# A chunked state-space scan with experts: scan steps of 1024 elements in place in PSUM, C by broadcasting DMA, the second half tile by tile

### Which function is being tuned?

```python
def step(h, inp):                       # h: [chunks, 128 channels, 64 states], reset to 0 for every chunk of 64 tokens
    dt, bt, ct, xt = inp
    dA = jnp.exp(dt[..., None] * A)
    h = dA * h + dt[..., None] * bt[:, None, :] * xt[..., None]
    y = jnp.einsum('mdn,mn->md', h, ct)
    return (h, y)
# attention branch: xn = rmsnorm(layernorm(x)); delta, B, C = projections of xn; y = scan; (y + z * D) @ out_proj.T
# x = x + layernorm(attention branch)
# expert branch on layernorm(x): gate = softmax, top 2 of 8 experts by a weight that is 0 for the others,
h = jax.nn.gelu(jnp.einsum('td,edh->teh', flat_x, W1) + b1, approximate=False)
y = jnp.einsum('teh,ehd->ted', h, W2) + b2
out = jnp.einsum('ted,te->td', y, cw)
# x = x + layernorm(out)
```

### Which lines change?

A step is now a whole tile of 128 tokens by 8 states: 1024 elements in two adjacent PSUM banks, 32 steps. The scan writes its result over its own input in PSUM; there is no state tile. C is no longer split in parts and shown by a matmul: ScalarE copies it in f32, it is stored to DRAM, and for every step one DMA reads 2 x 2 KB and writes them to all 128 partitions (512 KB), into a ring of four. In the first half the steps alternate between tiles 0 and 1, group by group; in the second half tile 2 goes through all its groups and then tile 3. The exponentials are 128 instructions of one half each, the weights and the B rows are loaded in pieces between the C loads, and the positions of the tiles' pieces in the loop are set anew. The last term is not added by GpSimd but taken up by eight more matmuls of the output projection.

```diff
-STEPS = HALVES * GROUPS * HCHUNKS
+UNIT = TCHUNKS * GROUP * CHUNK
+STEPS = TILES * GROUPS
+    order = [(j, g) for g in range(GROUPS) for j in range(HTILES)]
+    for j in range(HTILES, TILES):
+        order += [(j, g) for g in range(GROUPS)]
-STATE_RING = 3
-TERM_RING = 3
+DIRECT = {(TILES - 1, GROUPS - 1)}
+TERM_RING = 2
+C_RING = 4
+Y_RING = 3
-WARM_FROM, WARM_UNTIL = 24, 36
...
-        drive = [bank(f"drive{i}") for i in range(2)]
-        c_rows = [bank(f"c_rows{i}") for i in range(2)]
+        drive = [ctx.enter_context(nc.psum_tensor(f"drive{i}", [P, UNIT], F32)) for i in range(2)]
...
+            def c_load(i):
+                j, g = ORDER[i]
+                if i == STEP_OF[j // HTILES * HTILES, 0]:
+                    sp.wait_ge(c_stored, 16 * (j // HTILES + 1))
+                wait_for(sp, term_ready, i - C_RING + 1)
+                rows = c_dram[j * TCHUNKS:(j + 1) * TCHUNKS, g * GROUP:(g + 1) * GROUP, :]
+                sp.dma_start(c_ring[:, i % C_RING, :].rearrange("p (c f) -> p c f", c=TCHUNKS),
+                             rows.rearrange("c n t -> c (n t)").rearrange("(o c) f -> o c f", o=1)
+                             .to_broadcast([P, TCHUNKS, GROUP * CHUNK])).then_inc(c_loaded[i % C_RING], 16)
+            for i in range(C_RING, STEPS):
+                if i == C_STORE_AT:
+                    c_store(1)
+                c_load(i)
+                if W_UP_AT <= i < W_UP_AT + EXPERTS // 2:
+                    for e in range(2 * (i - W_UP_AT), 2 * (i - W_UP_AT) + 2):
+                        sp.dma_start(w_up[:, e, :], W1[e]).then_inc(ffn_loaded, 16)
...
+            def decay_of(h, g, n):
+                if n == 0 and h > 0:
+                    act.wait_ge(scanned, half_last_scan(h - 1, g) + 1)
+                nc.scalar.activation(decay[:, g, :, n, 1:CHUNK],
...
-                wait_for(pe, scanned, i - 1)
-                if WARM_FROM <= i < WARM_UNTIL:
-                    nc.tensor.matmul(drive[i % 2][:, :], ident_bf[:, :], ...
-                nc.tensor.matmul(c_rows[i % 2][:, :], chunk_rows[0:rows, c:c + 1].to_broadcast([rows, P]),
-                                 c_sb[0:rows, g * GROUP:(g + 1) * GROUP, :], start=True, stop=True).then_inc(c_shown, 1)
                 wait_for(pe, term_ready, i - 1)
+                for c in range(TCHUNKS):
...
+                    nc.tensor.matmul(to[:, n, :, :], u_rows[:, h * HBLOCKS + q, :], ...
...
-                nc.vector.tensor_tensor_scan(state[:, i % STATE_RING, :],
-                                             decay[:, decay_slot(h, g), w, :, :].rearrange("p n t -> p (n t)"),
+                nc.vector.tensor_tensor_scan(drive[i % 2][:, :],
+                                             decay[:, g, n * TCHUNKS:(n + 1) * TCHUNKS, :, :].rearrange("p c n t -> p (c n t)"),
                                              drive[i % 2][:, :], 0.0, ALU.mult, ALU.add).then_inc(scanned, 1)
-                nc.vector.tensor_tensor(to, state[:, i % STATE_RING, :].rearrange("p (n t) -> p n t", t=CHUNK),
-                                        c_rows[i % 2][:, :].rearrange("p (n t) -> p n t", t=CHUNK), ALU.mult).then_inc(term_ready, 1)
+                nc.vector.tensor_tensor(to.rearrange("p (n c t) -> p c n t", n=GROUP, c=TCHUNKS), by_chunk(drive[i % 2][:, :]),
+                                        by_chunk(c_ring[:, i % C_RING, :]), ALU.mult).then_inc(term_ready, 1)
...
-ATTEND_AT = (31, 41, 57, 67)
+C_STORE_AT, W_UP_AT, W_DOWN_AT = 12, 5, 16
+SPREAD_AT = (10, 18)
+ATTEND_AT = (31, 42, 53, 64)
-SLOTS_FROM = 36
-SLOTS_BESIDE, SLOTS_ALONE = 8, 2
+SLOTS_FROM = (38, 50, 61, 73, 83)
```

More of the change, by code:

```diff
@@ L46 @@
 GROUPS = STATE // GROUP
-STEPS = HALVES * GROUPS * HCHUNKS
 TCHUNKS = P // CHUNK
-TOGETHER = (7, 4)
+UNIT = TCHUNKS * GROUP * CHUNK
+STEPS = TILES * GROUPS
+HALF_STEPS = 2 * STEPS
 def scan_order():
[L56 to L60, removed]
+    order = [(j, g) for g in range(GROUPS) for j in range(HTILES)]
+    for j in range(HTILES, TILES):
+        order += [(j, g) for g in range(GROUPS)]
     return order
@@ L65, with adds_through, half_last_scan @@
 STEP_OF = {step: i for i, step in enumerate(ORDER)}
[L67 to L82, removed]
-STATE_RING = 3
-TERM_RING = 3
+DIRECT = {(TILES - 1, GROUPS - 1)}
+TERM_AT = {}
+ADD_AT = {}
+for _i, (_j, _g) in enumerate(ORDER):
+    if _g > 0:
+        TERM_AT[_i] = len(TERM_AT)
+        if (_j, _g) not in DIRECT:
+            ADD_AT[_i] = len(ADD_AT)
+def adds_through(j):
+    return max(ADD_AT[i] for i, (oj, _) in enumerate(ORDER) if oj == j and i in ADD_AT) + 1
+def half_last_scan(h, g):
+    return max(STEP_OF[j, g] for j in range(h * HTILES, (h + 1) * HTILES))
+TERM_RING = 2
+C_RING = 4
+Y_RING = 3
 PARTS = 3
@@ L222, in sandwich_kernel @@
         b_spread = [sb(f"b_spread{i}", [P, BLOCK, HBLOCKS, SPAN], BF16) for i in range(SPANS)]
[L223 to L230, removed]
+        c_flat = cb_store[0:STATE, 0:TOK]
+        c_ring = sb("c_ring", [P, C_RING, UNIT])
+        decay = sb("decay", [P, GROUPS, HCHUNKS, GROUP, CHUNK])
+        term = sb("term", [P, TERM_RING, UNIT])
+        y_acc = sb("y_acc", [P, Y_RING, UNIT])
+        warm = term[:, 0, 0:GROUP * CHUNK // 2].bitcast(BF16)
         z2T = sb("z2T", [P, Z2_RING, P])
@@ L250, in sandwich_kernel, with drive_bank @@
         misc = bank("misc")
-        zn_bank = (misc, c_rows[1])
+        def drive_bank(i, half):
+            return drive[i][:, half * 512:(half + 1) * 512]
+        zn_bank = (misc, drive_bank(1, 1))
         cb_bank = (h_bank[0], y_bank)
@@ L256, in experts_bank @@
         def experts_bank(j, e):
-            return drive[0] if j >= HTILES and e % 2 else y_bank
+            return drive_bank(0, 1) if j == TILES - 1 and e % 2 else y_bank
         def up_bank(unit):
@@ L263, in up_bank @@
                 return h_bank[unit % H_RING]
-            return (*h_bank, drive[1], c_rows[1])[unit % H_RING_LATE]
+            return (*h_bank, drive_bank(1, 0), drive_bank(1, 1))[unit % H_RING_LATE]
         def close_bank(j):
-            return c_rows[0] if j == TILES - 1 else misc
+            return drive_bank(0, 0) if j == TILES - 1 else misc
         x_loaded = [sem(f"x_loaded{h}") for h in range(HALVES)]
@@ L276, in sandwich_kernel @@
         c_stored = sem("c_stored")
-        c_loaded = [sem(f"c_loaded{h}") for h in range(HALVES)]
+        c_loaded = [sem(f"c_loaded{i}") for i in range(C_RING)]
         spread_loaded = [sem(f"spread_loaded{i}") for i in range(HALVES * SPANS)]
@@ L387, in tiles, with span_done @@
             return range(h * HTILES, (h + 1) * HTILES)
-        def last_use(h, k):
-            return max(i for i, (oh, g, _) in enumerate(ORDER) if oh == h and g * GROUP // SPAN == k)
+        def span_done(h, k):
+            return max(i for i, (j, g) in enumerate(ORDER) if j // HTILES == h and g * GROUP // SPAN == k) + 1
         @block.sync
@@ L400, in _, with c_store, spread @@
             sp.dma_start(x_in[:, HTILES:, :], x_dram[:, HTILES:, :]).then_inc(x_loaded[1], 16)
[L402 to L417, removed]
+            def c_store(h):
+                sp.wait_ge(c_flat_ready, h + 1)
+                sp.dma_start(c_dram[h * HCHUNKS:(h + 1) * HCHUNKS, :, :].rearrange("w n t -> n w t"),
+                             c_flat[:, toks(h)].rearrange("n (w t) -> n w t", t=CHUNK)).then_inc(c_stored, 16)
+            def c_load(i):
[7 more added lines that the diff above has]
+                             .to_broadcast([P, TCHUNKS, GROUP * CHUNK])).then_inc(c_loaded[i % C_RING], 16)
+            def spread(h, k, first, last):
+                for t in range(first, last):
                     sp.dma_start(b_spread[k][t:P:BLOCK, t, :, :].rearrange("s q n -> s (q n)"),
@@ L420, in spread @@
                                  ).then_inc(spread_loaded[h * SPANS + k], 16)
-            c_rows_of(0)
+            c_store(0)
+            for i in range(C_RING):
+                c_load(i)
             sp.wait_ge(spread_zeroed, 1)
             sp.wait_ge(b_rep_ready, 2)
-            spread(0, 1)
+            spread(0, 1, 0, BLOCK)
             sp.dma_start(b_down[:, :], b_down_in).then_inc(ffn_loaded, 16)
[L428 to L441, removed]
+            for i in range(C_RING, STEPS):
+                if i == C_STORE_AT:
+                    c_store(1)
+                c_load(i)
+                if W_UP_AT <= i < W_UP_AT + EXPERTS // 2:
+                    for e in range(2 * (i - W_UP_AT), 2 * (i - W_UP_AT) + 2):
+                        sp.dma_start(w_up[:, e, :], W1[e]).then_inc(ffn_loaded, 16)
+                for k in range(SPANS):
+                    part = i - SPREAD_AT[k]
+                    if 0 <= part < 4:
+                        if part == 0:
+                            sp.wait_ge(b_rep_ready, 4)
+                            sp.wait_ge(drive_shown, span_done(0, k))
+                        spread(1, k, part * 4, part * 4 + 4)
+                if W_DOWN_AT <= i < W_DOWN_AT + EXPERTS // 2:
+                    sp.wait_ge(u_turned, CHUNKS)
```

(147 more changed lines are left out.)

131 lines of the change are left out of this document (41 added, 90 removed).

### What does the profiler show before the change?

The page is one execution under the profiler, slowest core; times in us unless marked ns, Lnnn a source line. Parts: engine busy times, 40 slices in busy tenths (PEclk is TensorE's granted clock), DMA queues, the critical chain, the costliest instruction groups (busy, mean ns, idle before and its releaser), DMA issues.

```text
span 228.2 us, 3261 instructions; the slowest of 8 cores (220.4 to 228.2 us)
## 1 busy us (share of the span) xinstructions
PE 205.3 (90%) x1035; PEld 125.9 (55%) x1035; DVE 170.5 (75%) x320; ACT 102.9 (45%) x263; POOL 100.9 (44%) x94
## 2 busy tenths in 40 slices
PE   5886698859799999969999999999999989999991
PEld 1343332212344333725657666666676669999991
DVE  3679799999997997398855899865876897634313
ACT  2269485996199554023221232312131235666660
POOL 3619207858476664224533555663434464120000
PEclk9999955555555555575556999955559999999997
DMA  5002066110000660000000000000000000000000
GB/s 96 4 18 26 13 117 257 25 10 0 0 9 17 187 182 10 14 1 3 0 0 0 0 0 3 1 1 3 0 13 0 3 0 0 11 6 0 14 0 11
DMA packets 9465, 6.02 MB, mean 26 GB/s; under 512 B 2264, under 2 KB 8424, under 8 KB 9448
## 3 DMA queue, kind: packets, MB, share of 16 engines
q1 hardware_dynamic: 9448, 5.82, 10.4%
HBM read 4.96 MB, written 0.46 MB: 24 GB/s over the span
## 4 chain that ended last, share of the span: by engine, by line
PE 60%; issue 8%; DVE 4%; ACT 0%; POOLq 0%; POOL 0%; DVEq 0%; ACTq 0%
PE drive L781 15%; PE h_bank L861 12%; PE y_bank L874 10%; PE c_rows L800 8%; PE misc L823 4%; PE drive L776 2%; PE drive L874 2%; DVE state L1059 1%; PE drive L861 1%; PE c_rows L861 1%; PE misc L841 1%; PE h_bank L747 1%; DVE attn_shift L1097 1%; PE misc L833 0%; DVE term L1075 0%
## 5 line engine op out<-in xcount | busy, mean ns | idle before, releaser
L527 POOL TENSOR_TENSOR y_acc<-y_acc,term 128x512 f32<-128x512 f32 x56 | 71.2, 1272 | 52.7 <-DVE term L1075 52.5
L1059 DVE TENSOR_TENSOR_SCAN state<-decay,drive 128x512 f32<-128x512 f32 x64 | 77.8, 1217 | 18.8 <-PE drive L781 15.3
L781 PE MATMUL drive<-b_spread,u_rows 128*128 128x128 bf16 x256 | 66.6, 393 | 7.8 <-DVE state L1059 4.4
L648 ACT ACTIVATE hidden<-h_bank,late 128x128 f32<-128x128 f32 x96 | 31.4, 365 | 64.3 <-PE h_bank L861 63.6
L614 ACT ACTIVATE decay<-delta,a_neg 128x252 f32<-128x252 f32 (+1 forms) x88 | 45.5, 592 | 10.7 <-DVE state L1059 9.2
L781 PEld LDWEIGHTS drive<-b_spread,u_rows 128*128 128x128 bf16 x256 | 29.6, 123 | 32.8 <-DVE state L1059 12.4
L861 PE MATMUL h_bank<-z2T,w_up 128*128 128x128 f32 x192 | 37.9, 328 | 0.0
L1075 DVE TENSOR_TENSOR term<-state,c_rows 128x512 f32<-128x512 f32 x56 | 37.2, 665 | 0.0
L800 PE MATMUL c_rows<-c_sb,chunk_rows 12*128 12x512 bf16 (+1 forms) x64 | 34.5, 538 | 0.4 <-DVE term L1075 0.4
L861 PEld LDWEIGHTS h_bank<-z2T,w_up 128*128 128x128 f32 x192 | 30.2, 224 | 6.9 <-issue 6.4
L874 PE MATMUL y_bank<-w_down,hidden 128*128 128x128 f32 x192 | 30.7, 312 | 0.4 <-ACT hidden L648 0.4
(11 more groups left out here) (154 smaller groups left out, 184.0 us busy)
## 6 DMA issues: line engine op xcount, KB each, us to landing
w_up<-in_W SPq DMA_DIRECT2D x1, 2048.0 KB
w_down<-in_W SPq DMA_DIRECT2D x8, 256.0 KB
b_spread<-b_rep SPq DMA_DIRECT2D x48, 8.0 KB
x_in<-in_x SPq DMA_DIRECT2D x2, 128.0 KB, 3.0
out<-z_tok SPq DMA_DIRECT2D x4, 64.0 KB, 1.6
c_parts_dram<-cb_part SPq DMA_DIRECT2D x2, 96.0 KB, 2.4
c_sb<-c_parts_dram SPq DMA_DIRECT2D x6, 32.0 KB
late<-in_late SPq DMA_DIRECT2D x1, 160.5 KB, 3.5
```

The costliest lines, as they stand in the source:

```text
L527: nc.gpsimd.tensor_tensor(sums, sums, term[:, a % TERM_RING, :, :], ALU.add).then_inc(term_added, 1)
L648: nc.scalar.activation(hidden[:, unit % HIDDEN_RING, :], up_bank(unit)[:, 0:P], ACT.Gelu, bias=b_up[:, e, k:k + 1]).then_inc(hidden_ready, 1)
L781: last = nc.tensor.matmul(to[:, n, :, :], u_rows[:, h * HBLOCKS + q, :], b_spread[k][:, :, q, first:first + GROUP].rearrange("p t n -> p n ...
L1059: nc.vector.tensor_tensor_scan(state[:, i % STATE_RING, :], decay[:, decay_slot(h, g), w, :, :].rearrange("p n t -> p (n t)"), drive[i % 2 ...
```

### What were the times without the change?

| | before |
|---|---|
| time, median of 3 runs | 233.18 us (232.36 to 242.29) |
| profiled execution | span 228.2 us on the slowest core (the executions timed without a profile: median 233.18 us) |
| span of the cores | 220.4 to 228.2 us |
| TensorE matmul busy | 205.3 us (90%), 1035 instructions |
| VectorE busy | 170.5 us (75%), 320 instructions |
| ScalarE busy | 102.9 us (45%) |
| GpSimd busy | 100.9 us (44%) |
| bytes moved by DMA | 6.02 MB |

### What did the forecast say?

VectorE was taken to bound the first half, then TensorE until the last scan: 103 us to the first up projection, 80 us to the last scan, 31 plus 5 us after, 219 us profiled, so about 223 us, between 212 and 237 us.

### What happened to the run time?

The changed kernel takes 255.04 us (median of 4 runs, 253.19 to 258.69) against 232.79 us for the kernel before in the same session: a ratio of 1.096 (95% interval 1.087 to 1.104), so it is 9.6% slower. Ratios leave out executions more than 1.5% above the fastest of their kernel, or with one die slower at a lower clock; the profiled one, 258.69 us, is such an execution, though its two dies had nearly equal clocks (0.738 and 0.740). Its slowest core spans 256.4 us, its fastest 240.7 us, where the eight cores of the kernel before spanned 220.4 to 228.2 us.

The account below looks back on a forecast made before the run.

Parts of the forecast that it names:

- One step of 1024 elements: VectorE, first half: one new step estimated at 3.5 us, where two old steps cost 3.77 us.
- The exponentials on ScalarE: ScalarE: 63 rather than 45 us of exponentials, off the path if they end by about 100 us.
- The first up projection: End of the VectorE-bound part: nineteen new steps ahead of it, 66.5 in place of 67.7 us, start at 103 us.
- The strongest way to slower: C loads late: at 117 GB/s 4.5 us each, 19 us over 19 steps, 242 us; chance of slower 0.16.
- From the first up projection to the last scan: TensorE-bound part: 13 steps of 1.7 us, 72 blocks, 6 us attention, some 3 us gaps: 80 us, ending near 183 us.
- the forecast's 0.68 us a block: TensorE, before the last scan: about 0.68 us for each hidden block up and down, derived from 56 blocks of the old kernel.
- The removed C matmuls: TensorE path: C matmuls of steps 24 to 35 go; C cost 0.54 us a step, about 13 us over 28 old steps.
- The end: After the last scan: 56 blocks at 0.55 us rather than 72, 31 us, plus 5 us to finish.
- the forecast's 0.55 us: TensorE, after the last scan: time taken for each of the 56 remaining hidden blocks.
- a second risk: TensorE clock stays at 1.2 GHz longer because TensorE is idler in the first half; denser projections behind it speak against that.
- The expected 4%: Whole kernel: 219 us against 228.2 us in the profile, 4% less, so about 223 us.

### Why was the prediction wrong?

The prediction was 223 us with a range of 212 to 237 us and a chance of 0.68 of faster; the kernel took 255.04 us, 9.6% more than before.

**The main cause.** The change reads C from DRAM with one DMA per step that takes the same two 2 KB rows for all 128 partitions, and those reads are slow. With the same bytes, packets and queue, but 256 distinct rows of the weights as source of each load, the kernel took 235.6 us and was 3.4% slower than before rather than 9.6%. The source rows are thus the larger part of the loss: 19.4 us by the medians, some 14 us by the ratios (1.096 / 1.034 = 1.060), which are taken against the kernel before on the same chip. Ahead of the second half VectorE's products waited 22.4 us for C in the profiled execution, and not at all with distinct rows. The mean 2 KB packet lasts 173 ns with C's rows, 106 ns with distinct rows, 136 ns when two rows of the weights are repeated (242.6 us) and 269 ns when C's rows lie 32 KB apart (306.0 us). Repeating the rows is one part of the slowness (136 against 106 ns), and the addresses matter (269 against 173 ns); the rule for the addresses is not known. What makes C's own rows slower than repeated rows of the weights (173 against 136 ns) is not shown: with rows of the weights packed as C's are, the packets took 153 ns, but four executions lay between 237.4 and 263.7 us, so neither the packing nor the freshly written tensor is confirmed as the cause.

**Point by point.**
- One step of 1024 elements was put at 3.5 us on VectorE; it is 3.51 us. Right.
- The exponentials on ScalarE were put at 63 us and off the path. They took 52.5 us, and no scan waited for them in the changed kernel. The size was wrong, the place right.
- The first up projection was put at 103 us, on the condition that C comes in time. In the changed kernel it started at 130.1 us; with distinct rows at 102.2 us. The step that failed is that the forecast gave the C loads no time of their own: "at the 257 GB/s of the busiest slice 512 KB take 2.0 us and hide under the step". That rate was that of a load of weights, every packet from another row, and it says nothing of a load of two rows. C loads landed 8.6 us after issue in the median and up to 24.5 us, at 133 GB/s over the first half with the DMA engines 77% busy.
- The strongest way to slower was named as just this, late C: 1.0 us more on each of 19 steps, 19 us, and 242 us in all. Its mechanism and its size are about right: the slow rows cost 19.4 us by the medians, some 14 us by the ratios. That the size fits is in part luck, since the delay was not 1.0 us a step but seven waits of 0.5 to 8.1 us, 22.4 us together, and then 5.6 us more until the first up projection, as the `w_down` weights and the B rows came late through the same queue. The total of 242 us was too low because it was added to 223 us, and the kernel with prompt loads takes 235.6 us. A chance of 0.16 for slower was too low for a load that no row of the kernel before showed at work.
- From the first up projection to the last scan 80 us were put down; with distinct rows it is 75 us (102.2 to 177.3). That this looks right is luck: the 80 us were for 72 hidden blocks done by then, and 61 were. At the forecast's 0.68 us a block the 11 fewer are 7.5 us, so the work that was done took 2.5 us longer than forecast. The removed C matmuls are part of what went as forecast: TensorE is busy 78.1 of 90.2 us in the second half where before it was 85.3 of 88.6 us. (The forecast took 28 of them as about 13 us; at 0.54 us each they are 15 us.)
- The end was put at 31 us for 56 blocks plus 5 us, 36 us. This is the other step that failed, independently of the DMA: with distinct rows 56.0 us pass from the start of the last scan to the end, where before it was 43.9 us. At the start of the last scan 67 blocks are left (134 up matmuls, two to a block), where before there were 74: 7 fewer rather than 16. The 56 were read from the loop's table at turn 64, but TensorE's program has the drive of the last step in turn 60, where the table has 61 blocks done and 67 left. The 11 blocks more are 6 us at the forecast's 0.55 us. TensorE's wait for the last product is 5.1 us. Then 7.2 us of matmuls ran at a granted clock of 0.50, by estimate 3.6 us more than at full clock. The output projection of the last tile takes 3.9 us on 16 planes of sums, where before one folded plane took 0.4 us. Together these estimates make 18 of the missing 20 us. Moving the gate of the third tile behind the last product shortened the wait to 1.5 us, kept the clock up and took 5.2 us off this stretch, so waiting in program order is shown to be a part of it; the rest was read from the trace and not tried.
- The clock was named as a second risk. With distinct rows the granted clock was 0.50 in the first stage and 0.77 in the second (before 0.51 and 0.73), so there it did not come true; in the last stage it was 0.86 rather than 0.97, and 0.92 with the gate moved, so the wait for the last product is about half of it.

With distinct source rows and the gate moved the kernel takes 231.5 us against 230.7 us for the kernel before in that session (ratio 1.008). The expected 4% would not have been there even with prompt C.

The Trainium skill, "DMA: Bandwidth & Descriptors", section "Latency and other measured facts", has an entry on row pitches at large powers of two: for copies between memory tensors it measured 207 GB/s at a pitch of 512 KiB and 103 GB/s at 4 MiB, and infers, unverified, that the streams meet in one memory channel. The runs here agree only in that the pitch matters: C's rows at a pitch of 32 KB took 269 ns a packet and 306.0 us, those 2 KB apart 173 ns and 255.0 us. No run here tests the channels.

### What carries over to other kernels?

Before a matmul that spreads rows over the partitions is traded for a broadcasting DMA, time that very load: its rate is not that of a bulk load (here 512 KB took 8.6 us rather than 4.0 us from issue to landing), and here it made other transfers of its queue late (waits of 7.3 us for `w_down` and 4.5 us for the B rows). Where a coarse step holds PSUM banks from drive to product, put nothing between scan and product on VectorE that waits for another engine, at the last step above all. Count the work that is left from the turn in which TensorE's program has the last drive, not from the turn in which the scans end: for the changed kernel the first gives 67 blocks, as the trace has it, the second 56.

### What did the hardware show that was not expected?

VectorE's small instructions can last as long as a GpSimd add beside them. In the kernel with distinct rows:

```profile
138.36 2.35 POOL L527 TENSOR_TENSOR y_acc<-y_acc,term 128x1024 f32<-128x1024 f32 x1 [1.42 <-DVE term L1062]
...
138.58 2.15 DVE L1096 TENSOR_SCALAR gate_p<-gate_e,gate_r 128x8 f32<-128x8 f32 x1
```

The 8-column scaling takes 0.23 us elsewhere in this kernel; here it lasts 2.15 us and ends 20 ns after the add. With adds of 512 elements (1.27 us) the longest of these was 1.07 us. Here the doubled add doubled what a small instruction lost. The Trainium skill, "SBUF — State Buffer", section "Who interferes with whom", says that some VectorE operations share a pair of SBUF ports with GpSimd as an exclusive lock held for the whole instruction, `tensor_scalar` in its fast modes among them. The row agrees in that the scaling lasts as long as the add; which mode it ran in the trace does not show. How much of the kernel's time this is was not tried.

The second is the spread of the cores: with the slow C loads they spanned 240.7 to 256.4 us in one execution, with distinct rows 229.9 to 233.2 us. The cores do the same work, so the slow reads are uneven among them, and the metric takes the worst.
